# A graph layer on one core: statistics by batch-norm instructions, filler products in the head, and a new order around the window loop

### Which function is being tuned?

```python
h = jnp.maximum(_layernorm(x, axis=-1), 0.0)                 # x: 256 nodes x 1024
feat = jnp.concatenate([n_f[edge_src], n_f[edge_dst]], axis=1)   # n_f = h; 8448 sorted edges
e_hh = jax.nn.relu(feat[:128] @ W_hh + b_hh)                 # W_*: 2048 x 1024
e_oo = jax.nn.relu(feat[128:768] @ W_oo + b_oo)
e_ho = jax.nn.relu(feat[768:] @ W_ho + b_ho)
logit = (concatenate([e_hh, e_oo, e_ho]) @ W_a + b_a)[:, 0]
ex = jnp.exp(logit - segment_max(logit, edge_dst)[edge_dst])
alpha = ex / segment_sum(ex, edge_dst)[edge_dst]
z_f = segment_sum(alpha[:, None] * n_f[edge_src], edge_dst)
nf2 = jnp.concatenate([n_f, z_f], axis=1)
out = x + concatenate([relu(nf2[:64] @ W_hn + b_hn), relu(nf2[64:] @ W_on + b_on)])
```

### Which lines change?

In the head, two half-row statistics and their aggregate on VectorE replace a sum on VectorE and a squaring pass on ScalarE; the second half of x is requested before the ids, and TensorE does 18 and 3 products whose results are not used. Its first node product starts with the high parts alone and waits for low parts between its passes. On ScalarE three more casts stand ahead of a table, and the casts around the loop's start move. On GpSimd six low parts of W_hh, not four, stand ahead of its loop. The reciprocal of the oo counts on VectorE stands one group of low parts earlier. The logit of an hh edge is divided by the number of edges with the same two ends, counted by comparing the edges' ids on GpSimd, so that scattered sums are means already and the four later steps that divided by counts become two.

```diff
             sp.dma_start(x_sb[:, 0, :], x[0:P, :]).then_inc(x_in[0], 16)
+            sp.dma_start(x_sb[:, 1, :], x[P:N, :]).then_inc(x_in[1], 16)
             sp.dma_start(ids_rows_i[:, 0, :], src.rearrange("(t e) -> t e", e=P)).then_inc(ids_in, 16)
             sp.dma_start(ids_rows_i[:, 1, :], dst.rearrange("(t e) -> t e", e=P)).then_inc(ids_in, 16)
-            sp.dma_start(x_sb[:, 1, :], x[P:N, :]).then_inc(x_in[1], 16)
...
+            for a, numbers in enumerate((src, dst)):
+                nc.gpsimd.dma_start(first_i[:, a, :], row(numbers[0:P])).then_inc(first_in, 16)
...
+            pool.wait_ge(first_in, 32)
+            own(nc.gpsimd.tensor_copy(first_ids, first_i))
+            for a in range(2):
+                ins = ts(equal[:, a, :], first_ids[:, a, :], ids[:, a, 0:1], None, ALU.is_equal)
+            own(ins)
+            tt(same, equal[:, 0, :], equal[:, 1, :], ALU.mult).then_inc(same_ready, 1)
...
-            for n in range(HH, HH + 4):
+            for n in range(HH, HH + 6):
                 low_part(n)
-            low_after = {RING + 1 + 2 * i: HH + 4 + i for i in range(2 * KC - 4)}
+            low_after = {RING + 1 + 2 * i: HH + 6 + i for i in range(2 * KC - 6)}
...
-            centred(0)
             deviation(0)
-            centred(1)
-            high_part(OO_S)
             deviation(1)
             normed(0)
             normed(1)
+            high_part(OO_S)
...
-            high_part(HO_S)
+            for c in range(3):
+                high_part(HO_S + c)
             table_high(1, 1)
-            high_part(HO_S + 1)
+            high_part(HO_S + 3)
             table_high(1, 0)
-            for c in (2, 3, 4, 5):
+            for c in (4, 5):
...
             win_high(1, 1)
             high_part(HH + 4)
+            high_part(HH + 5)
             win_high(1, 0)
...
-            high_at = {1 + 2 * i: HH + 5 + i for i in range(2 * KC - 5)}
+            high_at = {2 + 2 * i: HH + 7 + i for i in range(2 * KC - 7)}
             high_at.update({22 + 3 * i: FILL + i for i in range(MORE)})
             assert all(t > hh_at(2 * (n - MORE - HH) + 1) for t, n in high_at.items() if 2 * (n - MORE - HH) >= HH_FIRST)
             transposed(0)
+            high_part(HH + 6)
...
+            nc.vector.memset(idle_ones.bitcast(F32), 1.0).then_inc(idle_ready, 1)
+
+            def moments(t):
                 dve.wait_ge(x_in[t], 16)
...
+                for h in range(HALVES):
+                    ins = nc.vector.bn_stats(out=parts[:, t, h, :], in_=x_sb[:, t, h * BANK:(h + 1) * BANK])
+                own(ins)
+                own(nc.vector.bn_aggr(out=mean_var[:, t, :], in_=parts[:, t, :, :]))
+                nc.vector.tensor_scalar(stats[:, 3, t:t + 1], mean_var[:, t, 1:2], EPS, None, ALU.add).then_inc(var_ready, 1)
+
+            def norm(t):
+                std, inverse, refined, factor, scale, shift = (stats[:, i, t:t + 1] for i in range(4, 10))
+                dve.wait_ge(std_ready, t + 1)
+                own(nc.vector.reciprocal(inverse, std))
+                own(nc.vector.scalar_tensor_tensor(out=refined, in0=inverse, scalar=stats[:, 3, t:t + 1], in1=inverse,
+                                                   op0=ALU.mult, op1=ALU.mult))
+                own(nc.vector.tensor_scalar(factor, refined, -0.5, 1.5, ALU.mult, ALU.add))
+                own(nc.vector.tensor_tensor(scale, inverse, factor, ALU.mult))
+                nc.vector.scalar_tensor_tensor(out=shift, in0=mean_var[:, t, 0:1], scalar=-1.0, in1=scale, op0=ALU.mult,
+                                               op1=ALU.mult).then_inc(norm_ready, 1)
+
+            moments(0)
+            moments(1)
+            norm(0)
+            dve.wait_ge(ids_in, 32)
+            nc.vector.tensor_copy(ids_rows, ids_rows_i).then_inc(ids_f, 1)
+            norm(1)
...
-                def first_read():
+                def missing():
                     dve.wait_ge(pairs_ready, NT + c + 1)
-                    own(nc.vector.tensor_scalar(work[:, c, :], cnt, 1.0, None, ALU.max))
-
-                def inverse():
-                    nc.vector.tensor_scalar(absent_[:, c, :], cnt, 0.0, ABSENT, ALU.is_equal, ALU.mult)
-                    own(nc.vector.reciprocal(work[:, c, :], work[:, c, :]))
-
-                def last_read():
-                    nc.vector.tensor_tensor(work[:, c, :], tot, work[:, c, :], ALU.mult).then_inc(sums_read, 1)
+                    own(nc.vector.tensor_scalar(absent_[:, c, :], p_hh[:, N:2 * N], 0.0, ABSENT, ALU.is_equal, ALU.mult))
 
                 def finish():
-                    dve.wait_ge(sums_read, NT + c + 1)
-                    own(nc.vector.scalar_tensor_tensor(out=means[:, c, 0, :], in0=work[:, c, :], scalar=ba_col[:, 0:1],
-                                                       in1=absent_[:, c, :], op0=ALU.add, op1=ALU.add))
-                return first_read, inverse, last_read, finish
+                    nc.vector.scalar_tensor_tensor(out=means[:, c, 0, :], in0=p_hh[:, 0:N], scalar=ba_col[:, 0:1],
+                                                   in1=absent_[:, c, :], op0=ALU.add, op1=ALU.add).then_inc(sums_read, 1)
+                return missing, finish
...
             low_part(OO_S)
-            members()
             h_low(0)
             low_part(OO_S + 1)
+            members()
             h_low(1)
...
-            low_parts(HO_S, {0: lambda: table_low(1, 1), 1: lambda: table_low(1, 0), 2: lambda: lots_group(2),
+            low_parts(HO_S, {1: lambda: table_low(1, 1), 2: lambda: (table_low(1, 0), lots_group(2)),
...
+            dve.wait_ge(same_ready, 1)
+            own(nc.vector.tensor_reduce(few_logit[:, FEW + 2:FEW + 3], same, AX.X, ALU.add))
+            own(nc.vector.reciprocal(few_logit[:, FEW + 3:FEW + 4], few_logit[:, FEW + 2:FEW + 3]))
             few_scaled_low(4)
             few_scaled_low(5)
             oo_read()
+            oo_inverse()
             low_part(HO_D + 4)
             win_low(0, 0, 4)
             win_low(0, 1, 6)
             low_part(HO_D + 6)
-            oo_inverse()
             oo_means()
...
-                        nc.vector.tensor_tensor(few_logit[:, 0:1], few_logit[:, FEW:FEW + 1], few_logit[:, FEW + 1:FEW + 2],
-                                                ALU.add).then_inc(hh_summed, 1)
+                        nc.vector.scalar_tensor_tensor(out=few_logit[:, 0:1], in0=few_logit[:, FEW:FEW + 1],
+                                                       scalar=few_logit[:, FEW + 1:FEW + 2], in1=few_logit[:, FEW + 3:FEW + 4],
+                                                       op0=ALU.add, op1=ALU.mult).then_inc(hh_summed, 1)
...
+            def idle_products(n):
+                for _ in range(n):
+                    nc.tensor.matmul(psum[:, 3, :], idle_ones[:, 0:P], idle_ones, start=True, stop=True, skip_group_check=True)
+
+
+            pe.wait_ge(idle_ready, 1)
+            idle_products(18)
...
+            idle_products(3)
...
+                    needs = {}
+                    if s == OO_S and c == 0:
+                        pe.wait_ge(hi_ready, 1)
+                        pe.wait_ge(hT_hi, 1)
+                        needs = {1: low_taken(OO_S), 2: (hT_lo, 1)}
+                    else:
+                        if s == OO_S and c % 2 == 0:
+                            pe.wait_ge(hT_lo, c // 2 + 1)
+                        pe.wait_ge(*low_taken(s + c))
                     for t in range(NT):
```

More of the change, by code:

```diff
@@ L104, in gnn_kernel @@
         fewT = few[:, 0:FEW * 4 * P].rearrange("p (t c e) -> p t c e", t=FEW, c=4)
+        idle_ones = few[:, 0:BANK]
         few_hot = few[:, FEW * 4 * P:FEW * 4 * P + (FEW - 1) * 2 * N].rearrange("p (t a n) -> p t a n", t=FEW - 1, a=2)
         few_scaled = sb("few_scaled", [P, 2, 2, N], F32R)
-        few_logit = sb("few_logit", [P, FEW + 2])
+        few_logit = sb("few_logit", [P, FEW + 4])
         hotT = sb("hotT", [P, 2, 2, P], F32R)
@@ L111, in gnn_kernel @@
         stats = sb("stats", [P, 10, NT])
+        parts = sb("parts", [P, NT, HALVES, 6])
+        mean_var = sb("mean_var", [P, NT, 2])
         pairs = sb("pairs", [P, NT, NTYPE, 2, N])
@@ L124, in gnn_kernel @@
         route_f = pairs_flat[0:1, D + ST * NB:D + ST * (NB + 7)].rearrange("p (i s) -> p i s", i=7)
+        first_i = pairs_flat[:, 256:256 + 2 * P].rearrange("p (a e) -> p a e", a=2).bitcast(I32)
+        first_ids = pairs_flat[:, 512:512 + 2 * P].rearrange("p (a e) -> p a e", a=2)
+        equal = pairs_flat[:, 768:768 + 2 * P].rearrange("p (a e) -> p a e", a=2)
+        same = pairs_flat[:, 128:256]
         x_sb = pairs_flat[:, 0:NT * D].rearrange("p (t d) -> p t d", t=NT)
@@ L157, in gnn_kernel @@
         w_in = [sem(f"w_in{i}") for i in range(RAW)]
-        (ids_in, small_one, small_in, bias_in, consts, bias_zero, bias_hi, bias_lo, dve_step, pool_step, ids_f, ids_T, ids_ready,
-         sum_ready, sq_ready, var_ready, std_ready, norm_ready, h_ready, hT_done, hT_hi, hT_lo,
```

(47 more changed lines are left out.)

### What does the profiler show before the change?

How to read it: one execution, slowest core, us unless ns; L and a number is a source line. 1 busy time by engine, 2 the same in 40 slices (tenths; PEclk the granted TensorE clock), 3 DMA queues, 4 the chain that set the end, 5 groups by cost and what they waited for, 6 DMA issues and landing times.

```text
span 363.5 us, 5200 instructions
## 1 busy us (share of the span) xinstructions
PE 331.7 (91%) x1670; PEld 271.7 (75%) x1670; DVE 261.3 (72%) x355; ACT 201.6 (55%) x376; POOL 206.5 (57%) x259
## 2 busy tenths in 40 slices
PE   0699999979999999796899999998989999999994
PEld 0578988858888877575687888876867778788883
DVE  4799689559735359753476776789898969965496
ACT  3855364251121178464487877785777756555541
POOL 3910796000048218714799999999545209995570
PEclk9999999989999999998899999998999999999998
DMA  7864314531331235611134333333000003477554
GB/s 282 309 227 177 115 60 173 174 115 60 115 117 61 112 116 166 203 37 58 60 117 143 147 115 117 117 117 103 14 0 3 1 2 130 173 275 264 197 177 115
DMA packets 15043, 46.04 MB, mean 127 GB/s; under 512 B 1638, under 2 KB 1770, under 8 KB 15018
## 3 DMA queue, kind: packets, MB, share of 16 engines
q1 hardware_dynamic: 14682, 45.16, 35.2%
q0 software_dynamic: 336, 0.55, 0.4%
HBM read 44.65 MB, written 1.05 MB: 126 GB/s over the span
## 4 chain that ended last, share of the span: by engine, by line
PE 80%; DVE 10%; ACT 3%; POOL 2%; issue 2%; DMA 1%; SPq 0%; ACTq 0%
PE psum L1004 52%; PE psum L1204 18%; PE psum L1194 4%; DVE psum L725 3%; PE psum L1100 2%; PE psum L1288 2%; POOL w_lo L338 1%; DVE table L721 1%; DMA pairs<-in_x 1%; DVE scratch L837 1%; DVE scratch L820 1%; ACT w_hi L416 1%; DVE scratch L825 1%; PE psum L1259 1%; PE psum L998 1%
## 5 line engine op out<-in xcount | busy, mean ns | idle before, releaser
L725 DVE SCALAR_TENSOR_TENSOR psum<-psum,wa_row 128x1024 f32<-128x1024 f32 (+1 forms) x82 | 99.7, 1221 | 53.0 <-PE psum L1204 37.5
L1204 PE MATMUL psum<-table,hotT 128*128 x300 | 91.6, 428 | 2.0 <-DVE psum L725 1.8
L365 POOL TENSOR_SCALAR scratch<-iota_win,bucketed 128x64 f32<-128x64 f32 x75 | 33.6, 448 | 78.7 <-ACT bucketed L473 44.6
L416 ACT CAST w_hi<-w_raw 128x1024 fp32r<-128x1024 f32 x52 | 53.8, 1048 | 34.9 <-PE psum L1004 33.9
L338 POOL TENSOR_TENSOR w_lo<-w_raw,w_hi 128x1024 fp32r<-128x1024 f32 x21 | 53.9, 2570 | 24.9 <-ACT w_hi L416 24.9
L1004 PE MATMUL psum<-w_hi,nfT_hi 128*128 128x512 f32 x176 | 58.3, 405 | 7.5 <-POOL w_lo L338 4.8
L1204 PEld LDWEIGHTS psum<-table,hotT 128*128 128x128 f32 x300 | 53.3, 195 | 13.4 <-issue 4.2
L1004 PE MATMUL psum<-w_lo,nfT_hi 128*128 128x512 f32 x176 | 56.7, 396 | 0.0
L1004 PE MATMUL psum<-w_hi,nfT_lo 128*128 128x512 f32 x156 | 50.6, 397 | 0.0
L1004 PEld LDWEIGHTS psum<-w_hi,nfT_hi 128*128 128x128 f32 x176 | 32.9, 191 | 16.6 <-POOL w_lo L338 6.5
L553 ACT CAST hotT<-psum 64x256 fp32r<-64x256 f32 x75 | 27.3, 365 | 31.9 <-PE psum L1194 31.3
(11 more groups left out here) (197 smaller groups left out, 461.8 us busy)
## 6 DMA issues: line engine op xcount, KB each, us to landing
w_raw<-in_L_gnn_W_oo SPq DMA_DIRECT2D x16, 512.0 KB, 4.3
w_raw<-in_L_gnn_W_ho SPq DMA_DIRECT2D x16, 512.0 KB, 3.2
w_raw<-in_L_gnn_W_hh SPq DMA_DIRECT2D x16, 512.0 KB, 3.7
w_raw<-in_L_gnn_W_hn SPq DMA_DIRECT2D x16, 512.0 KB, 3.2
w_raw<-in_L_gnn_W_on SPq DMA_DIRECT2D x16, 512.0 KB, 3.3
pairs<-in_x SPq DMA_DIRECT2D x2, 512.0 KB, 3.8
w_raw<-in_x SPq DMA_DIRECT2D x2, 512.0 KB, 4.0
wa_row<-in_L_gnn_W_a POOLq DMA_DIRECT2D x1, 512.0 KB, 4.9
```

The lines of the kernel that those rows point to most:

```text
L365: ts(added[:, q, 1, :], iota_win[:, :], bucketed[:, 1, t:t + 1], None, ALU.is_equal)
L416: nc.scalar.copy(slot_of(n)[0], w_raw[:, n % RAW, :]).then_inc(hi_ready, 1)
L725: return nc.vector.scalar_tensor_tensor(out=z, in0=z, scalar=0.0, in1=w, op0=ALU.max, op1=ALU.mult, accum_out=to)
L1204: ins = nc.tensor.matmul(pz[b][:, h * BANK:(h + 1) * BANK], hotT[:, b, a, :], win_rows[:, h * BANK:][:, bass.ds(at, BANK)], start=(a == DS ...
```

### How fast was the old version?

| | before |
|---|---|
| time, median of 3 runs | 365.39 us (362.0 to 366.66) |
| profiled execution, its time and its span | 365.27 us, 363.5 us |
| TensorE busy | 331.7 us, 91% of the span |
| VectorE busy | 261.3 us, 72% |
| GpSimd busy | 206.5 us, 57% |
| ScalarE busy | 201.6 us, 55% |
| chain that ended last, by engine | PE 80%, DVE 10%, ACT 3%, POOL 2% |

### What happened to the run time?

Change in run time: -5.3%.

The changed kernel takes 345.18 us (median of 4 runs, 345.16 to 345.59) against 365.11 us before (4 runs, 362.0 to 366.66): a ratio of 0.947, 95% interval 0.9439 to 0.9501, 19.9 us less.

A forecast was written before the change was run, and what follows sets the result against it. TensorE was taken to bound the kernel, so gains come from its idle or lower-clock stretches. Head 1.5, hand-overs 5.1, loop's start 8 and hh means 3 make 17.6 us off 365.4: 348 us, range 343 to 356.

The forecast's parts named there:

- the loop's start: Start of the loop: TensorE's 4.8 us wait for GpSimd's low parts and 3.3 us of lower clock go, counted 8 us.
- The clock: From 150 to 180 us TensorE is busy 25.3 of 30 us at granted clock 0.89, losing another 3.3 us.
- The two table hand-overs: TensorE's waits of 2.6 us (low part behind table subtraction) and 2.5 us (table low behind oo reciprocal) go: 5.1 us.
- the first term: First table hand-over: TensorE's 2.6 us wait for a low part queued behind a table subtraction, counted in full.
- The second: Second table hand-over: TensorE's 2.5 us wait for a table low queued behind the oo reciprocal, counted in full.
- The head: Before the ranks: h about 2 us earlier, partly taken back by VectorE's four low parts and membership table; 1.5 us.
- The idle products: In the head: they run while TensorE has nothing to do, and cost nothing.
- The hh means: From 245 to 255 us: 1.6 us idle, 1.6 us lower clock; VectorE's two reciprocals go away, counted 3 us.
- The way to no gain: Late lows ahead of the loop only move its stalls and eat the head's gain; hand-overs alone give about 360 us.

### Why was the prediction right?

It said 348 us, and 345.18 us was measured, 19.9 us less than before where 17.6 were counted. The sum was made of idle time of TensorE and of its lower clock, stretch by stretch, and every stretch gave what it was counted for, to within 0.2 us, or more.

- **The main cause: GpSimd was two low parts behind at the loop's start.** Counted: 8 us. In the kernel before, GpSimd made the one-hot rows of tiles 10 to 13, which wait for scatters, before the fifth and sixth low parts that TensorE's hh units asked for; TensorE waited 2.8 and 1.6 us for them, and its granted clock fell to 0.53 and 0.50 behind the waits. (The 4.8 us read for the count held 0.4 us of an earlier wait, which is still there.) With only the two loop bounds changed, from four to six low parts ahead of the loop, the old kernel took 357.96 us against 365.76; with only these two put back, the new one took 352.36 against 345.18. That is 7.8 us (4 to 9 by its interval) and 7.2 us, and 8.3 us between the two profiles, out of 20.
- **The clock is part of that cost, as said (counted 3.3 us, measured 2.7).** With products of no use put into the two waits of the old kernel, which stayed as long, the granted clock held 1.00 from 166 to 180 us and the time fell by 2.7 us (1.6 to 3.8). The Trainium skill, "TensorE: Matmul & The Clock Gate", section "What's actually happening", says that "the default state is throttled, and activity releases the throttle"; this pair of runs agrees, since nothing but products of no use was added.
- **The two table hand-overs.** Counted: 5.1 us, the two waits in full. Between the profiles they gave 3.98 and 2.36 us. With the first one's order put back the new kernel took 348.11 us, 2.9 us more. So the wait was sized right, and the first term was too low by what the profile of before lost behind it: from 74 to 90 us its clock was 0.89, which is 16 x 0.11 = 1.8 us and was not counted. That part is read from the rows; in the profile with the old order put back the clock stayed at 1.00. The second was tested by no run; it rests on the two profiles.
- **The head.** Counted: 1.5 us; it gave 2.56. h came 2.14 us earlier, as estimated at 2, and the first product followed it by 1.70 us, not 2.61; but the part that VectorE's row of low parts was to take back did not come: the ranks waited 0.28 us for it. Which of the batch statistics, the earlier request of x and the first passes on high parts brings how much was not tried. The idle products cost nothing, as said, and no gain of theirs is shown: without them the kernel took 345.32 us, inside the spread of the runs with them.
- **The hh means: the sum was right, its working only in part, and so by some luck.** Counted: 3 us, for VectorE's two reciprocals, read from ten microseconds of the kernel before as 1.6 us of idle time and 1.6 us of lower clock. It gave 2.98 us between the profiles, and with the old steps put back the new kernel took 348.7 us, 3.5 us more. The reciprocals were the right cause: two of 256 columns, 1.75 us each, lie on the chain in a stretch where VectorE, with 1.3 us a tile, is nearly as busy as TensorE. But the split was not right. One of the four runs with the old steps kept a mean granted clock of 1.000 and still took 347.72 us, so VectorE's own time costs 2.5 us, where 1.6 were counted; the other three ran at 0.992 to 0.994 and took about 1 us longer. And the ten microseconds, 245 to 255, held only the first reciprocal; the second lay behind them in the chain of the kernel before:

```profile
248.54 1.67 DVE scratch L837
...
263.84 1.75 DVE scratch L837
```

- **The way to no gain did not come.** It was that late weight loads and casts would only move the stall at the loop's start. GpSimd had made its sixth low part at 150.5 us, and TensorE asked for the fifth at 154.66 us.

The step that fell short is the size of two terms, the head (1.5, measured 2.6) and the first hand-over (2.6, measured 4.0 between profiles and 2.9 by the run): together 2.4 us, about what the sum lacks (17.6 counted, 19.9 measured). Put back one at a time, the two low parts, the first hand-over and the old steps for the hh means cost 7.2, 2.9 and 3.5 us, 13.6 of the 19.9; the rest, the head and the second hand-over above all, rests on the two profiles.

### What carries over to other kernels?

Where a helper engine has one program for two consumers, look at which of its items can be made before a loop and which must wait for the loop itself; two items moved ahead were worth 7 to 8 us here, for no work saved. A wait of the engine that bounds the kernel has two prices, its length and the lower clock that may follow it, so read the granted clock in the microseconds behind each wait before the wait is counted. And idle time and lower clock of a stretch can add up to the right gain by luck: look for the instructions that lie on the chain there, and count every one of them.

### What was not expected of the hardware?

The lower clock follows a wait in some executions and not in others. Behind the same wait of 2.6 us for a low part the clock of the stretch was 0.89 in the profile of before, and 1.00 in that of the old kernel with six low parts (76 to 90 us) and in that of the new kernel with the old hand-over (72 to 90 us). In the run with the filled waits it fell behind the second table hand-over, to 0.72 from 150 to 156 us, where before it had not. The spread of the times goes with it: 362.0 to 366.66 us before, 345.16 to 345.59 us in the changed kernel, which has no long wait left. The record of each execution bears it out: of 20 executions of the kernel before that were run beside the experiments, the two with a mean granted clock of 0.994 took 362.46 and 362.52 us, and the 18 with 0.974 to 0.987 took 363.23 to 366.94 us. That nothing but the clock makes the spread is not shown.

The granted clock in the rows did not tell the rate of the head. From 8 to 16 us before it reads 1.00, yet the 16 transposes of h took 3.65 us, 228 ns each, and in the changed kernel, behind the idle products, 2.13 us with a wait of 0.21 us for the second half of h inside; in an early stretch the length of one instruction is the safer sign. The lines of before, and of the changed kernel:

```profile
8.00:16.00 8.00, 4.01 (x17) 3.64 (x18) 5.35 (x19) 6.48 (x10) 7.35 (x16) 1.00 0.92 364
...
11.87 3.65 PE L998 MATMUL psum<-ident,h_sb 128*128 128x128 f32 x16 [5.68 <-ACT h_sb L401]
...
9.91 2.13 PE L1013 MATMUL psum<-ident,h_sb 128*128 128x128 f32 x16
```
